# A decoder in one launch: the second attention's key and value matrices folded into its query and output matrices

**Profiler page.** How to read it: one execution, slowest core, us unless ns; L and a number is a source line. 1 busy time by engine, 2 the same in 40 slices (tenths; PEclk the granted TensorE clock), 3 DMA queues, 4 the chain that set the end, 5 groups by cost and what they waited for, 6 DMA issues and landing times. The chain is left out here.

```text
span 1634.4 us, 29506 instructions
## 1 busy us (share of the span) xinstructions
PE 1416.4 (87%) x9657; PEld 1140.0 (70%) x9658; DVE 717.8 (44%) x2268; ACT 640.4 (39%) x1437; POOL 487.6 (30%) x548
## 2 busy tenths in 40 slices
PE   3999987999999999699997999955678898777598
PEld 3567765699999986467775899943455777645487
DVE  3467734300000006267752400037853563659585
ACT  2255542144444442146653244421234444323352
POOL 2455541022222210223322022215227534021330
PEclk8799998999999999779998999977789999988799
DMA  5800005456656633000002655520035875010000
GB/s 175 255 2 2 2 2 187 139 183 206 203 190 206 200 127 113 0 1 2 1 2 79 221 175 201 195 90 1 0 136 182 284 219 163 4 52 1 1 26 26
DMA packets 111838, 173.73 MB, mean 106 GB/s; under 512 B 20316, under 2 KB 88558, under 8 KB 111226
## 3 DMA queue, kind: packets, MB, share of 16 engines
q1 hardware_dynamic: 101567, 144.26, 27.6%
q0 software_dynamic: 10176, 28.24, 4.9%
HBM read 133.06 MB, written 39.35 MB: 105 GB/s over the span
## 5 line engine op out<-in xcount | busy, mean ns | idle before, releaser
L1384 ACT ACTIVATE kT<-ps,b_sb 128x128 f32<-128x128 f32 x312 | 114.7, 368 | 155.7 <-PE ps L1493 134.7
L672 ACT ACTIVATE wbuf<-ps 128x512 f32<-128x512 f32 (+1 forms) x256 | 123.4, 542 | 87.6 <-PE ps L910 87.2
L1493 PEld LDWEIGHTS ps<-qT,wbuf 128*128 128x128 f32 x1248 | 145.4, 192 | 3.9 <-issue 1.9
L1493 PE MATMUL ps<-qT,wbuf 128*128 128x128 f32 x1248 | 145.7, 275 | 1.7 <-issue 1.7
L1503 PE MATMUL ps<-L0f_second,kT 128*128 x624 | 141.1, 379 | 0.0
L270 POOL TENSOR_TENSOR sm<-sm,mhalf 128x4 f32<-128x4 f32 (+1 forms) x40 | 43.8, 1094 | 315.8 <-DVE sm L265 315.8
L1503 PEld LDWEIGHTS ps<-L0f_second,kT 128*128 128x128 f32 x624 | 115.5, 190 | 14.1
L334 ACT ACTIVATE xnT<-ps 128x512 f32<-128x512 f32 (+1 forms) x64 | 37.1, 596 | 199.8 <-PE ps L311 97.7
L910 PE MATMUL ps<-nmT_r,sel_r 32*128 32x256 f32 (+1 forms) x512 | 109.7, 428 | 0.0
L715 DVE CUSTOM_DVE_ANT_0 ps<-ps,ts 128x128 f32<-128x128 f32 (+1 forms) x256 | 83.2, 391 | 45.7 <-PE ps L886 45.7
L718 DVE TENSOR_REDUCE nmax<-ps 128x2 f32<-128x512 f32 x128 | 80.4, 684 | 49.2 <-PE ps L886 49.1
(11 more groups left out here) (442 smaller groups left out, 3191.4 us busy)
## 6 DMA issues: line engine op xcount, KB each, us to landing
wbuf<-in_L_w SPq DMA_DIRECT2D x66, 1024.0 KB, 5.5
tree_rows<-rt SPq DMA_DIRECT2D x3, 3151.0 KB, 26.1
prob<-tree_rows SPq DMA_DIRECT2D x69, 137.0 KB, 3.8
tree_outputs<-probT SPq DMA_DIRECT2D x69, 128.0 KB, 3.1
L0f_second<-in_L_w SPq DMA_DIRECT2D x8, 1024.0 KB, 11.9
ts<-in_L_b SPq DMA_DIRECT2D x58, 128.0 KB, 2.9
wbuf<-in_L_rec SPq DMA_DIRECT2D x3, 2048.0 KB, 8.5
expert_rows<-vbuf SPq DMA_DIRECT2D x2, 2048.0 KB, 10.5
```

The lines of the kernel that those rows point to most:

```text
L672: act.activation(PT[:, k, :, q0:], ps[:, a_bank("ST", b, k), :].rearrange("p (h s) -> p h s", h=2)[:, :, q0:], ACT.Exp, scale=scale).then_ ...
L1384: act.activation(hs[:, f, :], hidden(f), func, bias=b1_sb[:, v, f:f + 1]).then_inc(h_in, 1)
L1493: ins = pe.matmul(hidden(f), first[v][:, kk, f * P:(f + 1) * P], xgT[:, kk, :], start=(kk == 0), stop=(kk == KD - 1))
```

**Old kernel.**

- median of 3 runs: 1634.62 us (1631.44 to 1638.3)
- the profiled execution: 1636.16 us
- its span, first to last instruction: 1634.4 us
- PE busy: 1416.4 us (87%)
- PEld busy: 1140.0 us (70%)
- DVE busy: 717.8 us (44%)
- ACT busy: 640.4 us (39%)
- POOL busy: 487.6 us (30%)
- mean granted clock of PE: 0.924 of full speed

**Task.**

```python
def _L1_xattn_ref(value, key, query, Wv, Wk, Wq, Wo, bo):   # HEADS = 16, HEAD_DIM = 16
    v = value.reshape(N, Lv, HEADS, HEAD_DIM)
    k = key.reshape(N, Lk, HEADS, HEAD_DIM)
    q = query.reshape(N, Lq, HEADS, HEAD_DIM)
    v = jnp.einsum('nlhd,ed->nlhe', v, Wv)                  # Wv, Wk, Wq: 16x16, the same for every head
    k = jnp.einsum('nlhd,ed->nlhe', k, Wk)
    q = jnp.einsum('nlhd,ed->nlhe', q, Wq)
    energy = jnp.einsum('nqhd,nkhd->nhqk', q, k)
    attention = jax.nn.softmax(energy * EMBED ** (-0.5), axis=3)
    out = jnp.einsum('nhqk,nkhd->nqhd', attention, v).reshape(N, Lq, EMBED)
    return out @ Wo.T + bo

x = x + tanh(g_xattn[1]) * _L1_xattn_ref(ctx, ctx, _layernorm(x), ...)
```

**Change tried.** In attention 1, keys and values are no longer computed. The raw context columns (`ctxT`) are the keys that POOL masks, and the raw context rows are the values: SP loads 256 rows of each batch into `ts`, and ACT copies them into `va`. The key matrix is multiplied into the query's (`folded_query`), and the value matrix into the output's (`folded_out`), once, on the chip, at the end of experts 0: POOL builds three diagonal blocks (`own_block`) after its last scatter, PE transposes them, ACT copies them, PE multiplies them (one 128x128 product, two of 128x256), ACT copies the results; this stands between the late shared block and the transposes of the third normed block (`fold`). K0, K1 and V are left out of ACT's ring of banks. Output projection and queries use the folded matrices; PE no longer waits for the blocks in attention 1. The diff, cut to its core:

```diff
@@ phase_heads @@
-            wq, wk, wv, wo = (attw[:, slot, i] for i in range(4))
+            if l == 0:
+                wq, wk, wv, wo = (attw[:, slot, i] for i in range(4))
+            else:
+                wo = folded_out
...
-                    if b is not None:
+                    if b is not None and (l == 0 or kind not in ("K0", "K1", "V")):
                         no = d_no if kind in ("TOK0", "TOK1", "WO") else a_no
...
                     sync_tail(sp)
+                    if l == 1:
+                        for b in range(NBATCH):
+                            wait(sp, v_in, b)
+                            sp.dma_start(ts[:, :, :], a["ctx"][b * SEQ:(b + 1) * SEQ].rearrange("(t p) d -> p t d", p=P)).then_inc(ld_v, 16)
...
-                    if l == 1:
-                        for i in range(3):
-                            for m in range(KD):
-                                ins = pool.tensor_tensor(attw[:, slot, i, m, m * P:(m + 1) * P].rearrange("p (j c) -> p j c", c=HD),
...
-                        ins.then_inc(wbd, 1)
...
-                        pool.wait_ge(a_free, a_no[f"K{g}", b] + 1)
+                        if l == 0:
+                            pool.wait_ge(a_free, a_no[f"K{g}", b] + 1)
+                        source = kT[:, g, :] if l == 0 else ctxT[:, g, blk * BLK:(blk + 1) * BLK]
...
+                        else:
+                            act.wait_ge(ld_v, 16 * (b + 1))
+                            act.activation(room, ts[:, :, :].rearrange("p t (h c) -> p (t h) c", c=HD), ACT.Identity).then_inc(v_in, 1)
...
+                        else:
+                            ins = pe.matmul(ps[:, bank, :], folded_query, src[:, m, tok], start=True, stop=True)
...
-                        pe.wait_ge(a_free, a_no["V", b] + 1)
+                        if l == 0:
+                            pe.wait_ge(a_free, a_no["V", b] + 1)
+                        else:
+                            pe.wait_ge(v_in, b + 1)
@@ phase_experts, POOL, after the last scatter @@
+                    if shared:
+                        for i in range(3):
+                            ins = pool.tensor_tensor(own_block[i].rearrange("p (j c) -> p j c", c=HD), rep[:, i, :].unsqueeze(1).broadcast_to([P, GH, HD]),
+                                                     hmask[:, :].unsqueeze(2).broadcast_to([P, GH, HD]), ALU.mult)
+                        ins.then_inc(wbd, 1)
@@ phase_experts, ACT, end @@
+                        if shared and blk == 2:
+                            act.wait_ge(fold_full, 1)
+                            act.activation(own_block_T, ps[:, 6, 0:3 * P].rearrange("p (i c) -> p i c", i=3), ACT.Identity).then_inc(fold_in, 1)
+                            act.wait_ge(fold_full, 2)
+                            act.activation(folded_query, ps[:, 6, 3 * P:4 * P], ACT.Identity).then_inc(fold_in, 1)
+                            act.activation(folded_out, ps[:, 7, :].rearrange("p (k d) -> p k d", k=KD), ACT.Identity).then_inc(fold_in, 1)
                         norm_T(blk)
@@ phase_experts, PE, end @@
+                    def fold():
+                        pe.wait_ge(wbd, 1)
+                        pe.wait_ge(xT_in, 4)
+                        for i in range(3):
+                            ins = pe.transpose(ps[:, 6, i * P:(i + 1) * P], own_block[i], ident[:, :])
+                        ins.then_inc(fold_full, 1)
+                        pe.wait_ge(ld_att[1], 16)
+                        pe.wait_ge(fold_in, 1)
+                        turned = [own_block_T[:, i, :] for i in range(3)]
+                        pe.matmul(ps[:, 6, 3 * P:4 * P], turned[0], turned[1], start=True, stop=True)
+                        for k in range(KD):
+                            ins = pe.matmul(ps[:, 7, k * D:(k + 1) * D], turned[2], attw[:, 1, 3, k, :], start=True, stop=True)
+                        ins.then_inc(fold_full, 1)
+                        pe.wait_ge(fold_in, 3)
...
+                        if shared and blk == 2:
+                            fold()
                         norm_T(blk)
```

More of the change, by code:

```diff
@@ L173, in decoder_kernel @@
         seen = ts[:, 0, :]
+        own_block = [attw[:, 1, i, 0, 0:P] for i in range(3)]
+        own_block_T = attw[:, 1, 0:3, 1, 0:P]
+        folded_query, folded_out = attw[:, 1, 0, 0, P:2 * P], attw[:, 1, 2]
         hT = hbuf[:, :].rearrange("p (f t) -> p f t", f=NF)
@@ L621, in keep_keys @@
                             act.wait_ge(km_in, 4 * blk)
-                        bias = col("L0_bk", m) if l == 0 else 0.0
-                        act.activation(kT[:, m, :], ps[:, a_bank(f"K{m}", b), :], ACT.Identity, bias=bias).then_inc(a_free, 1)
+                        act.activation(kT[:, m, :], ps[:, a_bank(f"K{m}", b), :], ACT.Identity, bias=col("L0_bk", m)).then_inc(a_free, 1)
                     def keep_queries(b, m):
@@ L635, in keep_values @@
                     def keep_values(b):
-                        act.wait_ge(a_full, a_no["V", b] + 1)
                         if b >= 2:
@@ L681, in _ @@
                             b = due(f"K{m}", unit)
-                            if b is not None:
+                            if b is not None and l == 0:
                                 keep_keys(b, m)
@@ L807, in project @@
                         blk = b // 2
-                        for k in parts(m):
-                            ins = pe.matmul(ps[:, bank, :], w[:, k, m * P:(m + 1) * P], src[:, k, blk * BLK:(blk + 1) * BLK],
-                                            start=(k == parts(m)[0]), stop=(k == parts(m)[-1]))
+                        tok = slice(blk * BLK, (blk + 1) * BLK)
+                        if l == 0:
+                            for k in range(KD):
+                                ins = pe.matmul(ps[:, bank, :], w[:, k, m * P:(m + 1) * P], src[:, k, tok], start=(k == 0), stop=(k == KD - 1))
+                        else:
+                            ins = pe.matmul(ps[:, bank, :], folded_query, src[:, m, tok], start=True, stop=True)
                         ins.then_inc(a_full, 1)
@@ L824, in values @@
                             for k in range(KD):
[L825 to L829 removed]
+                                ins = pe.matmul(ps[:, bank, t * D:(t + 1) * D], ctxT[:, k, tok], wv[:, k, :], start=(k == 0), stop=(k == KD - 1))
                         ins.then_inc(a_full, 1)
```

25 lines of the change are left out of this document (10 added, 15 removed).

**Predicted.** The prediction took TensorE (PE) to bound the attention's batches and POOL's chain its start. Start 3.1, keys 7.4 and values 8.3, less 2.1 for the clock, fold 0, gave 16.7 us and 1618 us, range 1612 to 1627.

**Outcome.** Faster: a run takes 1.1% less time than it did.

The changed kernel takes 1616.35 us (median of 4 runs, 1613.58 to 1618.29) where the kernel before took 1633.61 beside it (4 runs, 1631.44 to 1638.30): a ratio of 0.9888, 95% interval 0.9866 to 0.9909. That is 17.3 us less; 16.7 were forecast. The interval reaches from 14.9 to 21.9 us, so the timing alone doesn't tell 16.7 from 17.3. The profiled execution took 1618.29 us.

What follows compares the result with a forecast made beforehand.

Steps and rivals of the forecast that it cites:

- The start: Opening of attention 1: POOL no longer builds six blocks or waits for copied keys, first scores sooner; gain 3.1 us.
- The keys: Attention 1, key products leave PE: 3.7 us for the second block, 3.7 for the later two; gain 7.4 us.
- The values: Eight batches of attention 1: four small PE products leave each, 1.08 us a batch; gain 8.3 us.
- mechanism put forward there: Later batches with queries: POOL's bias holds DVE's moments; masks and bias 2.7 us sooner let 2.7 of 2.9 pass.
- The clock: Second block of attention 1: PE's clock rises later without key products; loss between 0 and 4.2, taken as 2.1 us.
- The fold: End of experts 0: about 4.2 us of work hidden by PE's idle time and POOL's drain; cost 0.
- The sum: Whole kernel: 3.1 + 7.4 + 8.3 - 2.1 = 16.7 us gained, giving 1618 us.
- A: Behind attention 1's second block, PE's clock stays down until the first output projection; 31 us more, 1647 us; chance 0.08.
- B: Between batches of attention 1, DVE or ACT becomes the bound; the values' 8.3 us is lost, 1626 us; chance 0.2.
- C: End of experts 0: the fold isn't hidden and costs 4.2 us, 1622 us; chance 0.07.
- D: Attention 1: nothing is lost to the clock, 1616 us; chance 0.2.

Runs made afterwards that it cites:

- keys alone: Only the key half of the change against the kernel before: values still multiplied on PE, output matrix not folded; 1626.44 us, ratio 0.9950.
- values alone: Only the value half against the kernel before: raw context rows as values, folded output matrix, keys and queries projected as before; 1624.90 us, ratio 0.9950.
- late masks' run: Changed kernel with POOL's masks of the third and fourth block held until an earlier output projection; the two later batches with queries took 19.94 and 20.39 us.
- doubled scores: Changed kernel with the second eight of the first batch's score tiles computed twice; first maxima 2.95 us later, next distance 13.06 us where it was 14.72.
- warm start: Changed kernel with first-block masks before buffer clearing, first scores waiting for half the masks and queries, and useless PE products in idle time; 1617.13 us, ratio 0.9892.
- five folds: Changed kernel with the fold's three products done five times at the same place; first expert phase 423.7 us.
- late fold: Changed kernel with the fold put behind the third block's transposes; first expert phase 426.7 us.

**Why the prediction was right.**

**The start** gained 3.23 us for 3.1 forecast, and for the reason given: POOL's chain without blocks and wait.

**The keys** were right: 3.67 for the second block's pair (keys alone), 3.7 forecast; 1.7 for each later pair, 1.83 forecast.

**The values** passed whole where DVE had 1.24 us of slack, and DVE's slack of 0.16 was forecast to the hundredth. The loads of raw rows landed in 2.6 to 2.9 us where 3 to 6 were taken, and no engine waited for one. In the two batches with queries, 2.55 and 2.54 were gained of the 2.73 forecast for keys and values together. Of the mechanism put forward there, the pair of runs with values alone shows the hold: with the bias beside DVE's moments 0.15 pass, without it 0.89. Masks and bias did come earlier (2.6 us against the maxima's copy, 2.7 forecast); that this is what let the gain through is argued. What I had wrong about it showed in the late masks' run: the hold depends on where the bias falls, not on how late it is.

The Trainium skill, page "SBUF — State Buffer", section "SBUF: two separate sides", states that VectorE and GpSimd share a pair of ports under an exclusive lock: an instruction of VectorE with two inputs from SBUF and one of GpSimd that reads SBUF exclude each other for a whole instruction. The trace agrees: 2.30 us for such an instruction of DVE beside a bias, 0.16 without one.

**The clock** is the step that was mis-sized. I took the middle of 0 and 4.2, a loss of 2.1; the first distance gained 4.55 of 3.7 + 1.08 = 4.78, so 0.2 was lost. The reason I gave, that the key products raise the clock, doesn't hold: keys alone and the whole change show the rise without them, at about the same place in the order of the mixed units (2.9 to 3.0 us of them at half clock, as many as the 3.1 before: 707.00 to 709.27 and 712.98 to 713.8). That place isn't fixed: in values alone, which keeps the key products, the clock rose amid them, at 708.9, behind only 2.3 us of mixed units (703.24 to 705.52). So whether the products add to the rise where they stand stays open; they aren't needed for it. The row I rested on showed a rise *at* the products' end (713.8, when they had ended at 713.05), and I read it as a rise *by* them. The Trainium skill's rule on the clock (page "TensorE: Matmul & The Clock Gate", section "Part 1: The HAM clock gate"), weighed in the prediction, gave the better number (0 lost). The score stretch still shows 0.50 with PE busy for 2.00 of 2.00 us. The runs with doubled scores and with the warm start together suggest why, without showing it: that column counts a PE that is waiting for DVE's maxima between tiles as busy. Which work raises the clock isn't settled: it rose under scores alone (doubled), behind products alone (ahead of the scores), and not under products between single score tiles. Nor was anything tried that tells the time since PE's last idle stretch from the amount of its work.

**The fold** cost nothing, as forecast, with 3.3 us from first transpose to last copy for 4.2. Both covers that I named are real, and put outside the first it costs 2.9.

**The sum.** The attention gained 19.3 where 16.7 were forecast: 1.9 from the clock's smaller loss, and 1.2 at its end, which gained more than its last values because the clock fell once there (863.3 to 873.6) instead of twice (at 874.2 and 881.1 in the trace before); less 0.4 in the two batches with queries. The end has both lengths, 38.9 and 40.6 us, in kernels that differ only ahead of this attention (five folds, late fold), so this part isn't the change's; with the longer end the attention would have gained 17.6. The other phases took 1.4 more, 1.3 of them in experts 1, which I don't explain: values alone and the doubled scores, with the same end, had 228.6 and 228.7 there. That leaves 17.9 between the profiled executions and 17.3 between the medians. That 17.3 stands so near to 16.7 is partly luck: the attention gained 2.6 more than forecast, and the 1.4 that the other phases took more hid half of it. Rivals A, B and C did not come; D, nothing lost to the clock, is what came but for 0.2, and that its 1616 is the measured time to a few tenths is luck as well.

**What to carry to other kernels.**

Cost a removed product by its row in its own batch, and ask at each place who holds the next wait: here the same 1.08 us was worth all of it, nearly nothing, or most of it again once another engine's instruction had moved by 2.6 us. New work costs nothing under a cover that is named and measured (here PE's wait for DVE's last norm, and behind it the drain at the phase's end), and 2.9 us once it stands 10 us further on. A clock's rise that stands behind a piece of work in one trace is no evidence that this work caused it; a run without that work is.

**What was not expected of the hardware.**

POOL's drain at the end of a phase lasts long where POOL issued many indirect DMAs: 7.50 us in experts 0 (78 of them), 4.23 in experts 1 (38), 8.97 in the trees (96), against 0.93 to 2.56 in the phases without. From these rows an estimate is some 80 ns for each, beyond about 1.1 us; it ends two of the phases.

Score tiles of 32 rows run abreast on PE, and a product of 128 rows between them breaks this up. Four tiles together took 2.09 us at the lower level of the clock; one tile between two products took as long:

```profile
691.63 2.08 PE L897 MATMUL ps<-xnT,attw 128*128 128x512 f32 x2
693.63 2.07 PE L898 MATMUL ps<-hbuf,qT 32*128 32x512 f32 x2
695.63 2.08 PE L897 MATMUL ps<-xnT,attw 128*128 128x512 f32 x2
```

So four products cost 12.2 us where their own time, by the rows at this level, is 7.4.
